# A scan and a mixture of experts in one program: written out, with a work table for each pair of channels

## The edit

The bodies and the loop go: all 512 pairs are written out, with constants in every wait and address. A table gives each pair its turns and a second one its share of the next chunk's preparation. Only chunk 0 is prepared ahead of the first pair; the projections of chunks 1 to 7 stand under pairs 0 to 13, and each chunk prepares the one behind it. The first norm goes by quarters, the second norm's scaling is ScalarE's. Of the 64 scatters of tokens 6 stand ahead of the pairs and one behind each of the first 58. The expert turns start at pair 62; those of the 35 live tiles end at pair 484, the last 4 tiles (39 instead of 40) fill the last 28 pairs. On TensorE spread of pair s+1 stands ahead of the turns of pair s, the out product lags three steps instead of two, and the down products take a bank of the turns instead of the reduction's. On GpSimd the product of a step (hid) stands behind the product of the pair instead of ahead, reads C without the copy `c_now`, and scatters of results wait by themselves. On VectorE the order in a pair stays mult, gate, scan.

```diff
-TILES = 2 * T // SLOT + E
+FULL = 2 * T // SLOT
+TILES = FULL + E - 1
+LAG = 3
+SCATTERS_FIRST = 6
+MOE_FIRST = 62
+MOE_LIVE, LIVE_TILES = 484, 35
+def turns_by_pair():
+    experts, done, by_pair = expert_turns(), 0, []
+    live = LIVE_TILES * (KS + 1)
+    for s in range(PAIR_COUNT):
+        c, at, here = s // PAIRS, s % PAIRS, []
+        if at in PRODUCT_AT and c + 1 < NC:
+            here.append((PRODUCT_AT[at], c + 1, 0))
+        elif at in DOWN_AT and c > 0:
+            here.append(("down", c - 1, DOWN_AT[at]))
+        if s < MOE_LIVE:
+            due, most = (s - MOE_FIRST + 1) * live // (MOE_LIVE - MOE_FIRST), 1
+        else:
+            due, most = live + (s - MOE_LIVE + 1) * (len(experts) - live) // (PAIR_COUNT - MOE_LIVE), 2
+        while done < due and len(here) < most:
+            here.append(experts[done])
+            done += 1
+        by_pair.append(here)
...
-        def bodies(eng, body):
-            body(0, ORDER)
-            with eng.Fori(1, BODIES - 1) as b:
-                body(b, ORDER)
...
 (GpSimd)
+            for j in range(SCATTERS_FIRST):
+                scatter_x(j)
+            for s in range(PAIR_COUNT):
+                if s:
+                    state_by_c(s - 1)
+                    after_turns(BY_PAIR[s - 1])
+                if s + SCATTERS_FIRST < 2 * NT:
+                    scatter_x(s + SCATTERS_FIRST)
...
 (VectorE)
+            for s in range(PAIR_COUNT):
+                mult(s)
+                if s:
+                    gates(BY_PAIR[s - 1])
+                    scan(s - 1)
...
 (TensorE)
+            spread(0)
+            for s in range(PAIR_COUNT):
+                if s + 1 < PAIR_COUNT:
+                    spread(s + 1)
+                if s % 2 == 0 and s <= 2 * (NC - 2):
+                    left_right(s // 2 + 1)
+                if s % 2 == 1 and s <= 2 * (NC - 2) - 1:
+                    transpose_y(s // 2 + 2)
+                if s % 4 == 3 and s >= 7:
+                    reduce_quad((s - 7) // 4)
+                turns(BY_PAIR[s])
```

More of the change, by code:

```diff
@@ L44 @@
 ALU, ACT, AX = mybir.AluOpType, mybir.ActivationFunctionType, mybir.AxisListType
[L45 to L54, removed]
+SCATTERS_FIRST = 6
+MOE_FIRST = 62
+MOE_LIVE, LIVE_TILES = 484, 35
+WORK_AT = dict(conv=11, tanh=15, silu=16, clip=19, log=20, split=23, store=32, stack=36)
+WORK_PARTS = dict(conv=3, silu=3, log=2, split=7)
+PRODUCT_AT = {18: "delta", 21: "b", 24: "c"}
+DOWN_AT = {6: 0, 8: 1}
+BIAS_AT, TAILS_AT = 61, 16
@@ L55, in body_turns, with expert_turns @@
+def expert_turns():
+    turns = [("rows", 0, 0)]
+    for i in range(TILES):
         for k in range(KS):
-            if k == TR:
+            if k == TR and i + 1 < TILES:
                 turns.append(("rows", i + 1, 0))
             turns.append(("step", i, k))
-    for j in range(BODY):
-        for n, kind in enumerate(("delta", "b", "c")):
-            turns.insert(HALF_TURNS * j + FIRST_TURN + 3 * n, (kind, j, 0))
-    return turns
-HALF_TURNS = (BT * (KS + 1) + 3 * BODY) // BODY
-FIRST_TURN = 14
@@ L67 @@
[L67 to L88, removed]
-            done += 1
[L90 to L94, removed]
+    return turns
@@ L97, in mamba_and_experts, with work_at @@
+BY_PAIR = turns_by_pair()
+TURNS = [t for here in BY_PAIR for t in here]
+NUMBER = {t: i for i, t in enumerate(TURNS)}
+def work_at(s):
+    c, at, here = s // PAIRS + 1, s % PAIRS, []
+    if c < NC:
+        for name, first in WORK_AT.items():
+            if 0 <= at - first < WORK_PARTS.get(name, 1):
+                here.append((name, c, at - first))
+    return here
 def mamba_and_experts(nc, x, gam, bet, w_up, b_up, conv_w, conv_b, w_dl, b_dl, w_b2, w_c2, a_log,
@@ L230, in mamba_and_experts, with ge @@
         s_f, s_tf, s_mix, s_fin = (sem(k) for k in ("s_f", "s_tf", "s_mix", "s_fin"))
[L232 to L233 removed]
+        CONSTS = 19
         KD = 7
         STORES = 16 * 5
[L237 to L242, removed]
[L244 to L263 removed]
+        def ge(eng, s, n):
+            if n > 0:
                 eng.wait_ge(s, n)
@@ new lines, in load_weights @@
+            def load_weights(i):
+                row = sp.value_load(row_i[0:1, i:i + 1], min_val=0, max_val=(E - 1) * KS)
+                new = sp.value_load(new_i[0:1, i:i + 1], min_val=0, max_val=1)
+                with sp.If(new > 0):
+                    for k in range(KS):
+                        ge(sp, s_o, KS * (i - 1) + k + 1)
+                        sp.dma_start(wring[:, k, :], w_all[bass.ds(row + k, 1), :, :].rearrange("a p c -> p (a c)")
+                                     ).then_inc(s_w[k], 16)
+                with sp.Else():
+                    for k in range(KS):
+                        ge(sp, s_o, KS * (i - 1) + k + 1)
+                        sp.sem_inc(s_w[k], 16)
@@ new lines, in _ @@
+            store_parts(0)
+            load_stack(0)
+            for s in range(PAIR_COUNT):
+                c, at = s // PAIRS, s % PAIRS
+                if at == TAILS_AT:
+                    sp.wait_ge(s_lr, NC)
+                    ge(sp, s_dn, 2 * c)
+                    sp.dma_start(tails[:, :, :], tails_d[:, :, cols(c)]).then_inc(s_tails, 16)
+                for name, cc, r in work_at(s):
+                    if name == "store":
+                        store_parts(cc)
+                    elif name == "stack":
+                        load_stack(cc)
+                if s == MOE_FIRST - 8:
+                    sp.wait_ge(s_ytr, NC)
+                    sp.wait_ge(s_table, 1)
+                    load_weights(0)
+                for turn, i, k in BY_PAIR[s]:
+                    if turn == "step" and k == 0 and i:
+                        load_weights(i)
+                if s == (NC - 1) * PAIRS + 12:
+                    sp.wait_ge(s_bm, (NC - 1) * PAIRS)
+                    sp.wait_ge(s_hc, (NC - 1) * PAIRS)
+                    sp.wait_ge(s_partd, STORES * NC)
+                    for c in range(NC):
+                        sp.dma_start(x_again[c], x[0, cols(c), :].rearrange("(n p) c -> p n c", p=P)).then_inc(s_again, 16)
@@ L353, in _ @@
+            for turn, i, k in BY_PAIR[PAIR_COUNT]:
+                if turn == "step" and k == 0:
+                    load_weights(i)
             sp.wait_ge(s_gated, NC)
             sp.wait_ge(s_carry, NC * QUADS)
-            sp.wait_ge(s_partd[LATE], STORES * (NC - AHEAD))
             sp.wait_ge(s_res, 16 * SH * TILES)
@@ L439, in _, with after_turns @@
-            bodies(pool, body)
-            state_by_c(BODIES, -1, None)
-            pool.wait_ge(s_oev, TILES)
+            def after_turns(here):
+                for turn, i, k in here:
+                    if turn == "step":
+                        hidden(i, k)
+                        if k == LAG and i:
+                            scatter_results(i - 1)
+            for j in range(SCATTERS_FIRST):
[6 more added lines that the diff above has]
+                    scatter_x(s + SCATTERS_FIRST)
+                if s % PAIRS == BIAS_AT:
+                    bias_rows(s // PAIRS)
@@ L622, in _, with turns @@
-            bodies(act, body)
-            save_carry(BODIES, -1)
-            evict_out(BODIES, -1)
+            def turns(here):
+                for turn, i, k in here:
+                    if turn == "rows":
+                        evict_rows(i)
+                        if i + 1 < TILES:
+                            load_rows(i + 1)
+                    elif turn == "delta":
+                        softplus(i, 0)
+                    elif turn == "b":
+                        evict_b(i)
+                    elif turn == "c":
+                        evict_c(i)
+                    elif turn == "step":
+                        tanh_and_up(i, k)
+                        if k == LAG - 1 and i:
+                            evict_out(i - 1)
@@ new lines, in _ @@
+            scale_rows(0)
+            scale_rows(1)
+            evict_columns(0)
+            evict_halves(0)
+            scale_rows(2)
+            evict_columns(1)
+            tanhs(0)
+            scale_rows(3)
+            act.wait_ge(s_rex, 1)
+            act.activation(small(4, NT), small(3, NT), ACT.Exp).then_inc(s_rex2, 1)
+            softplus(0, 0)
+            softplus(0, 1)
+            evict_b(0)
+            evict_c(0)
+            softplus(0, 2)
+            for c in range(4, NC):
+                scale_rows(c)
@@ new lines, in _ @@
+            act.wait_ge(s_setup, 2)
+            act.wait_ge(s_table, 1)
+            for s in range(D_RING - 1):
+                load_delta(s)
+            for s in range(PAIR_COUNT):
+                if s + D_RING - 1 < PAIR_COUNT:
+                    load_delta(s + D_RING - 1)
+                act.wait_ge(s_dl[s % D_RING], 16 * (s // D_RING + 1))
+                ge(act, s_scan, s - 1)
+                act.activation(a_bank[s % 2][:, :], dl_ring[:, s % D_RING, :], ACT.Exp,
+                               scale=a_neg[:, s % PAIRS:s % PAIRS + 1]).then_inc(s_exp, 1)
```

(198 more changed lines are left out.)

806 lines of the change are left out of this document (283 added, 523 removed).

## What the kernel has to compute

```python
xn = layernorm(x)
y = layernorm(xn) * gamma + beta
left, right = split(y @ W_up + b_up)                  # 128 channels each
u = silu(causal_conv3(left))
delta = softplus(u @ W_delta + b_delta); Bm = u @ W_B; Cm = u @ W_C
h[t] = exp(delta * A) * h[t-1] + (delta * u) * Bm[t]  # 128 channels x 64 states
s = xn + ((sum(h * Cm) + u * D) * silu(right)) @ W_down + b_down
p = softmax(top2(xn @ gate))                          # 2 of 8 experts a token
moe = sum(p[e] * ((silu(xn @ w1[e]) * (xn @ w3[e])) @ w2[e]))   # inner width 1024
out = x + s * silu(moe)
```

## Baseline

| | |
|---|---|
| median of three runs | 1604.9 us |
| the profiled execution: its time, its span | 1603.06 us, 1601.2 us |
| busy: PE, DVE, POOL, ACT | 1287.1, 1272.6, 1083.5, 709.5 us |
| chain that ended last: PE, DVE, issue, POOL, ACT | 44, 20, 12, 6, 5% of the span |
| mean granted TensorE clock | 0.883 of full speed |

### One profiled run, no edit

How to read it: one execution, slowest core, us unless ns; L and a number is a source line. 1 busy time by engine, 2 the same in 40 slices (tenths; PEclk the granted TensorE clock), 3 DMA queues, 4 the chain that set the end, 5 groups by cost and what they waited for, 6 DMA issues and landing times.

```text
span 1601.2 us, 24298 instructions
## 1 busy us (share of the span) xinstructions
PE 1287.1 (80%) x5646; PEld 913.5 (57%) x5646; DVE 1272.6 (79%) x1785; ACT 709.5 (44%) x1542; POOL 1083.5 (68%) x1006
## 2 busy tenths in 40 slices
PE   3963178998989888998899889989899889777840
PEld 3831055676667665776667556766676667543420
DVE  7620569887888979887888798878988688989959
ACT  1221335553545445453554354535454345544521
POOL 0067247776687867776787577866877587878863
PEclk9986589999999999999999999989999999955555
DMA  5932454455454735553464365445548543444446
GB/s 167 222 98 96 149 176 133 151 156 161 121 149 143 217 116 152 170 146 107 146 211 129 106 195 167 136 133 163 155 135 280 158 127 118 129 138 131 133 145 210
DMA packets 158372, 243.20 MB, mean 152 GB/s; under 512 B 27520, under 2 KB 70656, under 8 KB 158208
## 3 DMA queue, kind: packets, MB, share of 16 engines
q10 hardware_dynamic: 96576, 145.35, 31.9%
q1 hardware_dynamic: 54720, 77.11, 15.9%
q0 software_dynamic: 6912, 18.95, 3.2%
HBM read 196.63 MB, written 44.72 MB: 151 GB/s over the span
## 4 chain that ended last, share of the span: by engine, by line
PE 44%; DVE 20%; issue 12%; POOL 6%; ACT 5%; another core or an unknown queue 3%; ACTq 2%; DMA 1%; DVEq 1%; SPq 0%; POOLq 0%
PE bank L1155 20%; DVE arena L873 12%; PE bank L1074 12%; PE bank L1050 5%; PE bank L1103 4%; POOL arena L415 4%; DVE arena L898 2%; ACTq L552 2%; POOL hid L424 2%; DVE gt L924 1%; PE bank L985 1%; DVEq L242 1%; DVE arena L941 1%; DVE arena L939 1%
## 5 line engine op out<-in xcount | busy, mean ns | idle before, releaser
L415 POOL TENSOR_TENSOR arena<-arena,c_now 128x512 f32<-128x512 f32 x512 | 671.1, 1313 | 229.5 <-DVE arena L873 198.9
L873 DVE TENSOR_TENSOR_SCAN arena<-bank,carry,arena 128x512 f32<-128x512 f32 x512 | 653.3, 1276 | 2.9 <-ACT bank L594 2.9
L1155 PE MATMUL bank<-xgT,wring 128*128 128x256 f32 x2240 | 543.3, 386 | 0.0
L594 ACT ACTIVATE bank<-arena,a_neg 128x512 f32<-128x512 f32 x512 | 355.1, 693 | 336.3 <-DVE arena L873 299.5
L1155 PEld LDWEIGHTS bank<-xgT,wring 128*128 128x128 f32 x2240 | 437.0, 195 | 63.6 <-ACT xgT L540 0.6
L898 DVE TENSOR_TENSOR arena<-bank,b_rep 128x512 f32<-128x512 f32 x512 | 353.4, 690 | 121.7 <-PE bank L1103 78.9
L1103 PE MATMUL bank<-stack,pick 128*128 128x512 f32 x512 | 296.0, 582 | 50.3 <-DVE arena L898 40.5
L1074 PE MATMUL bank<-wring,hid 128*128 128x256 f32 x1120 | 305.4, 396 | 26.5 <-POOL hid L424 14.8
L424 POOL TENSOR_TENSOR hid<-gt,ue 128x256 f32<-128x256 f32 x320 | 236.3, 739 | 107.5 <-DVE gt L924 107.5
L1074 PEld LDWEIGHTS bank<-wring,hid 128*128 128x128 f32 x1120 | 212.6, 196 | 91.1 <-POOL hid L424 39.5
L615 ACT ACTIVATE th<-bank 128x256 f32<-128x256 f32 x320 | 120.5, 376 | 312.5 <-PE bank L1155 276.3
(11 more groups left out here) (162 smaller groups left out, 698.6 us busy)
## 6 DMA issues: line engine op xcount, KB each, us to landing
arena<-delta_d ACTq DMA_DIRECT2D x512, 256.0 KB, 3.9
wring<-in_w_all SPq DMA_DIRECT2D x64, 384.0 KB, 4.5
x_sorted<-arena SPq DMA_DIRECT2D x2, 5418.0 KB, 39.3
xg<-x_sorted ACTq DMA_DIRECT2D x42, 256.0 KB, 3.3
arena<-results SPq DMA_DIRECT2D x16, 512.0 KB, 6.8
xn<-in_x SPq DMA_DIRECT2D x4, 1024.0 KB, 9.0
stack<-parts_d SPq DMA_DIRECT2D x16, 256.0 KB, 6.1
tails<-tails_d SPq DMA_DIRECT2D x8, 512.0 KB, 4.8
```

The source lines that it names most:

```text
L415: pool.tensor_tensor(p_ring[:, s % P_RING, :], h_ring[:, s % H_RING, :], c_now[:, :], ALU.mult).then_inc(s_hc, 1)
L594: act.activation(a_bank[s % 2][:, :], dl_ring[:, s % D_RING, :], ACT.Exp, scale=a_neg[:, s % PAIRS:s % PAIRS + 1]).then_inc(s_exp, 1)
L873: v.tensor_tensor_scan(out=h_ring[:, s % H_RING, :], data0=a_bank[s % 2][:, :], data1=b_ring[:, s % B_RING, :], initial=carry[:, q:q + 1], ...
L1155: ins = pe.matmul(gu_bank[i % 2][:, m * SLOT:(m + 1) * SLOT], wring[:, kk, (2 * m + h) * P:(2 * m + h + 1) * P], xgT[:, t % 2, h, :], star ...
```

## Measured

Slower: a run takes 2.5% more time than it did.

The changed kernel took 1645.37 us (median of 10 runs, 1640.09 to 1648.09) against 1603.28 us for the kernel before (median of 10): a ratio of 1.0254, 95% interval 1.0228 to 1.0279, so 2.5% slower. The time lies outside the predicted range and on the other side of no change.

A forecast was written before the change was run, and what follows sets the result against it. The prediction took TensorE, at 2.37 us a pair in the kernel before, as the tighter bound. It summed 285 us to the expert steps, 1118 for their stretch, 70 for the last 28 pairs and 57 for the end: 1530 us, range 1475 to 1585.

The forecast's parts named there:

- First scan at 115 us: At the kernel's start: with only chunk 0 prepared before it, the first scan comes at 115 us, 100 us earlier.
- the first 62 pairs in 170 us: Pairs without expert work: GpSimd's product and scatter leave about 2.5 us a pair; with the other projections, 170 us in all.
- experts from 285 us: Start of the live expert steps: first scan at 115 us plus 170 us for the first 62 pairs gives 285 us.
- the other chunks' projections: Under the first 62 pairs: projections of the chunks other than chunk 0 cost about 15 us of the 170 us.
- The expert stretch of 422 pairs at 2.65 us, 1118 us: The 35 live tiles fall on 422 pairs instead of 448, at 2.65 us a pair, 1118 us.
- 2.46 us a pair: TensorE's work in the expert stretch: 0.88 us for spread and reduction, plus 1.49 us grown by 448/422 to 1.58.
- at 93% busy, from the earlier spread and the lag of three steps: TensorE in the expert stretch: 93% busy thanks to both order changes, so 2.46 us of work takes 2.65 us.
- The last 28 pairs in 70 us: The pairs behind the last live expert step take about 70 us.
- 57 us for the end: The end of the kernel, behind the last pairs, takes some 57 us as before.
- The strongest way to be slower: Packed stretch: TensorE waits on GpSimd, whose step product stands behind the pair's; 2.95 us a pair, end near 1657 us.
- Writing the program out brings nothing by itself: Whole kernel: writing all pairs out instead of looping gives no gain of its own.

## Afterwards

### Why the prediction was wrong

The main cause of the slower time: VectorE does its instructions in the order in which they are given, and in each pair the gate (the product that needs ScalarE's tanh and copy of the newest expert step) stands ahead of a scan whose inputs are ready. VectorE waited 209.5 us at the gate in all, 182.6 of them in the stretch of the live expert steps, against 79.5 and 78.2 before. With the gate moved behind the scan, and nothing else touched, the changed kernel took 1543.89 us instead of 1645.37, 3.6% less than the kernel before instead of 2.5% more. With the gate left ahead but serving a step one pair older it took 1529.82 us, 4.8% less than the kernel before. So it is the wait for the newest step that costs, and it reaches TensorE: in the expert stretch the profile puts 101 us of TensorE's idle time down to VectorE, 67 before, and 50 with the gate behind the scan.

What the change did to that wait: it puts the spread (TensorE's product that VectorE's mult reads) of the next pair ahead of the expert step. The mult is then done early, and VectorE meets the gate while the step's products still run; the late scan makes the next mult late, and TensorE waits for that mult in front of its next spread, 91.5 us in all against 40.5 before (in the expert stretch 55.9 against 30.4). With all the spreads put back behind the turns the kernel took 1618.32 us: VectorE's wait at the gate fell to about 30 us, but the one at the mult, which stands ahead of the scan as well, rose from 38.1 to 231.2. With the gate moved as well it took 1624.29 us, no measurable gain. Each half has to be right: the spread early and the gate out of the scan's way.

Two things stay open. Why the kernel before waits little at both places (79.5 us at the gate, 78.9 at the mult) is not shown; its spreads stand behind the turn in three pairs of four, and its gate's place cost it only 1.8%. And with the spreads behind the turns the changed kernel was still 1.2% slower than the kernel before, so the early spread by itself accounts for about half of the 2.5%; where the rest comes from was not tested.

Point by point, the forecast first:

- First scan at 115 us, the first 62 pairs in 170 us, so experts from 285 us: measured 102 and 172, so 274. The start was cut as forecast, and GpSimd set the pace as forecast: from 160 to 274 us it was busy 101 of 114 us. That the 170 us came out so well is partly luck. There 52 scans took 114 us, 2.2 each instead of 2.5, but the first 13, with the other chunks' projections among them, took 58 us, so the projections cost some 29 us (an estimate from these two rates) instead of 15.
- The expert stretch of 422 pairs at 2.65 us, 1118 us: measured 1205 us, 2.86 a pair. This is the step that failed. It was reckoned from TensorE's work, 2.46 us a pair, "at 93% busy, from the earlier spread and the lag of three steps", as if the earlier spread could only help. The work was nearly right, 2.51 us a pair; the overlap was not: TensorE was busy 88.0% of the stretch, less than the 90.8% before. With the gate behind the scan the same stretch took 1122.6 us, 91.5% busy, so the sum fits a kernel whose scans are not held back. The place of the gate, the same before, does not come up in it; what had changed was how early VectorE gets to the gate, with the step's products still running.
- The last 28 pairs in 70 us: measured 90, and 70.4 with the gate behind the scan. The same cause. With the start 11 us too high, the stretch 87, these pairs 20 and the end 19 us too low, the sum was 115 us short of the 1645 us.
- 57 us for the end: measured 75.6, and 76.0 with the gate behind the scan, so another cause. The kernel before needs 67 us from its last scan to the end, so the term was read 10 us too short; the rest, some 9 us, goes with steps of the last empty tile that still follow the last scan: the results are read back 19.4 us behind the start of that scan instead of 10.9.
- The strongest way to be slower, TensorE waiting on GpSimd at 2.95 us a pair, 1657 us: the size was close, the engine was not. TensorE's out products waited 4.4 us for GpSimd's product hid in the expert stretch, and 14.2 us in that of the kernel before; its waits for VectorE were the 101 us named above.
- That the expert steps begin 64 us later than before is not the cause: with the steps begun at pair 34, 44 us sooner, they ended 14 us sooner, and the time was 1631.82 us.
- "Writing the program out brings nothing by itself" was not measured alone, nor were the lag of three steps, the place of hid or the new table of turns.

### What to carry to other kernels

In an engine that works in order, ask of each instruction that waits for another engine what stands ready behind it, and how new the thing is that it waits for. An order that costs little can turn dear when a producer elsewhere moves, though the order itself stays: here, with the next pair's spread moved ahead on TensorE, VectorE reached its gate earlier, and the order mult, gate, scan, which cost the kernel before 1.8%, cost the changed one some 6%. Serving a step one iteration older, or putting the waiting instruction behind the ready one, removes most of that cost. To see it, look at that engine's waits and at what stands ready behind each; its busy time hardly moves (979 us in the stretch against 983), and a wait with nothing ready behind it does little harm (119.8 us of waits at the gate were left when it stood behind the scan).

### What the runs showed of the hardware

Where TensorE stood idle longer, it was also busy longer for the same work. In the expert stretch (4837, 4839 and 4838 matmul records) it was busy 1060.31 us in the changed kernel, 1026.85 with the gate behind the scan and 1013.12 with the gate one pair later, at a mean granted clock of 0.97, 0.99 and 0.99; it was idle 145, 96 and 79 us. The mean clock does not account for all of it: with the spread put back behind the turns it was 0.97 too, and TensorE was busy 1029.68 us (280 to 1440 us, 4825 records). One way in which it comes about shows in the windows view around one stall of the changed kernel (window in us, its length; busy PE, PEld, DVE, ACT, POOL with their instructions; granted clock, DMA share, GB/s):

```profile
1025.00:1028.20 3.20, 2.91 (x13) 2.21 (x13) 0.69 (x1) 0.48 (x2) 1.25 (x1) 1.00 0.35 81
1028.20:1030.70 2.50, 0.00 (x0) 0.00 (x0) 2.24 (x4) 1.37 (x3) 0.54 (x1) 1.00 0.55 179
1030.70:1033.90 3.20, 3.19 (x9) 2.63 (x10) 2.44 (x3) 0.29 (x2) 2.68 (x3) 0.63 0.21 71
1033.90:1036.40 2.50, 2.50 (x10) 2.08 (x9) 0.00 (x0) 0.03 (x1) 0.00 (x0) 0.79 0.35 84
```

TensorE does nothing from 1028.2 to 1030.7, and in the two stretches behind the clock is granted at 0.63 and 0.79 on average, that is for part of them at its lower level, 1.2 instead of 2.4 GHz. The out products that begin at 1032.25 then took 1.91 us instead of 1.02 to 1.13, and the gate and up products at 1033.95 took 2.38 instead of 1.89; the next gate came after a wait of 3.88 us. Here the idle time ended with an addition of VectorE that stands behind the scan that the gate had held up. So a late gate can make the next expert step slower, and the next gate later. The Trainium skill tells of this in "TensorE: Matmul & The Clock Gate", "HAM oscillation — how this bites in real kernels": gaps in TensorE's work bring the clock down, and the work behind the gap pays for it. The trace agrees in kind: the lower clock came behind the 2.5 us in which TensorE did nothing. How much of the 100 us is the clock's share was not measured apart; TensorE's busy time alone differs by 33 us between the changed kernel and the one with the gate behind the scan.
